# A two-layer graph network over 16 batches: degree products on neighbouring columns, and the first and the last batch in halves

### Which function is being tuned?

```python
# x: [16, 512, 128] f32, adj: [16, 512, 512] int32 of 0 and 1
h = relu(layernorm(x))
for (w_rel, w_root, b) in ((w_rel1, w_root1, b1), (w_rel2, w_root2, b2)):
    out = h @ w_root + b                       # punct mask = (adj == 1) & (adj != 1): empty
    mask = (adj == 1)
    deg = maximum(mask.sum(axis=1), 1.0)       # per column node
    out = out + (einsum('bij,bid->bjd', mask, h) / deg) @ w_rel[1]
    h = elu(out)
out = x + h
```

### What does the change do?

The degree product of node block c takes the 128 neighbouring columns of that block, where it took every fourth column; the reciprocals then lie in the tile by blocks, and are written to DRAM as 512 pieces of four bytes, where they were 128 pieces of 16. The row is read as before. The adjacency is loaded in two transfers with a semaphore each, and the mask is signalled by halves. TensorE does 28 transposes of the identity ahead of its first product. The first batch is normalised, rounded and multiplied in halves. In layer 2 of the last batch, aggregation, division, linear products, exponential, transposes, sum and store are done in two halves of 256 nodes, and VectorE instead of GpSimd makes its rest of the division. The orders of all engines are written anew.

```diff
+    def columns(half):
+        return slice(0, N) if half is None else slice(half * N // 2, (half + 1) * N // 2)
+
+    def blocks(half):
+        return slice(0, K) if half is None else slice(half * K // 2, (half + 1) * K // 2)
+
+    def upto(b, half):
+
+        return b + 1 if half is None else b + 1 + half
...
+            def load_adj(b, half):
+
+                wait(sp, mask_done, 2 * (b - ADJ + 1))
+                sp.dma_start(adj_in[b % ADJ][:, blocks(half), :], adj_rows[b][:, blocks(half), :]
+                             ).then_inc(adj_loaded[b % ADJ][half], 16)
...
+            def store(b, half=None):
+                sp.wait_ge(out_done, upto(b, half))
+                sp.dma_start(out_rows[b][:, blocks(half), :], out_sb[b % TWO][:, blocks(half), :]
+                             ).then_inc(out_stored[b % TWO], 16)
...
             def save_rdeg(b):
                 sp.wait_ge(rdeg_done, b + 1)
-                sp.dma_start(rdeg_all[b].rearrange("(q c) -> q c", c=K), rdeg[b % TWO][:]
+                sp.dma_start(rdeg_all[b].rearrange("(c q) -> q c", q=P), rdeg[b % TWO][:],
+                             allow_slow_non_contiguous=True
                              ).then_inc(rdeg_saved[b % TWO], 16)
...
             def step(s):
-                if PROMPT <= s < BATCHES:
-                    save_rdeg(s)
-                if has(s - 4):
-                    store(s - 4)
-                if PROMPT <= s < BATCHES:
-                    spread_rdeg(s)
-                if has(s + 3):
-                    load_adj(s + 3)
-                if has(s + 6):
-                    load_x(s + 6)
+                load_adj(s, 0)
+                spread_rdeg(s - 2)
+                load_adj(s, 1)
+                load_x(s + 4)
+                store(s - 7)
+                save_rdeg(s - 1)
...
             load_x(0)
-            load_adj(0)
+            load_adj(0, 0)
+            load_adj(0, 1)
...
+            def raise_clock():
+
+                pe.wait_ge(constants_set, 1)
+                for i in range(28):
+                    nc.tensor.transpose(deg_ps[:, i % K * P:(i % K + 1) * P], ident[:], ident[:])
+
+            def aggregate_first_hi(half):
+                if half == 0:
+                    pe.wait_ge(h0_hi_half_done, 1)
+                    pe.wait_ge(mask_done, 1)
+                else:
+                    pe.wait_ge(h0_hi_done, 1)
+                    pe.wait_ge(mask_done, 2)
+                for k in range(half * K // 2, (half + 1) * K // 2):
+                    nc.tensor.matmul(agg_ps[0][:], h0_hi[0][:, k, :], mask[0][:, k, :], start=(k == 0), stop=False)
...
+            def aggregate_hi(layer, b, h_hi, h_hi_done, half=None):
+
+                bank = agg_ps[0] if half == 1 else agg_ps[layer]
+                if half == 1:
+                    pe.wait_ge(n_done[0], b + 1)
+                else:
+                    wait(pe, n_done[layer], b)
                 pe.wait_ge(h_hi_done, b + 1)
-                pe.wait_ge(mask_done, b + 1)
+                pe.wait_ge(mask_done, 2 * (b + 1))
+                c = columns(half)
                 for k in range(K):
-                    nc.tensor.matmul(agg_ps[layer][:], h_hi[b % TWO][:, k, :], mask[b % MASKS][:, k, :],
+                    nc.tensor.matmul(bank[:, c], h_hi[b % TWO][:, k, :], mask[b % MASKS][:, k, c],
                                      start=(k == 0), stop=False)
...
+            def rel_lo(layer, b, half=None):
+                bank = v_ps[0] if half == 1 else v_ps[layer]
+                pe.wait_ge(n_lo_done[layer], upto(b, half))
+                c = columns(half)
+                nc.tensor.matmul(bank[:, c], weights_hi[:, layer, 0, :], nT_lo[layer][b % TWO][:, c],
+                                 start=False, stop=True).then_inc(linear_done[layer], 1)
...
-                halves = mask[b % MASKS][:].bitcast(BF16).rearrange("p k (q c t) -> p k c q t", c=K, t=2)
+                halves = mask[b % MASKS][:].bitcast(BF16).rearrange("p k (j t) -> p k j t", t=2)
                 for c in range(K):
                     for k in range(K):
-                        mm = nc.tensor.matmul(deg_ps[:, c:c + 1], halves[:, k, c, :, 1], ones[:],
+                        mm = nc.tensor.matmul(deg_ps[:, c:c + 1], halves[:, k, c * P:(c + 1) * P, 1], ones[:],
                                               start=(k == 0), stop=(k == K - 1))
                 mm.then_inc(deg_summed, 1)
...
             def step(s):
-                if has(s - 1):
-                    aggregate_hi(1, s - 1, minus_h1_hi, h1_hi_done)
...
+                sum_degrees(s)
+                transpose_h0(s)
+                transpose_h1(s - 2)
+                transpose_h2(s - 4)
+                root_lo(1, s - 3, minus_h1T_lo, h1T_lo_done)
+                root_hi(0, s - 1, h0T_hi, h0T_hi_done)
+                rel_hi(1, s - 3)
+                aggregate_hi(0, s, h0_hi, h0_hi_done)
+                rel_hi(0, s - 1)
+                rel_lo(1, s - 3)
+                root_lo(0, s - 1, h0T_lo, h0T_lo_done)
+                aggregate_hi(1, s - 2, minus_h1_hi, h1_hi_done)
+                rel_lo(0, s - 1)
+                aggregate_lo(0, s, h0_lo, h0_lo_done)
+                aggregate_lo(1, s - 2, minus_h1_lo, h1_lo_done)
+                root_hi(1, s - 2, minus_h1T_hi, h1T_hi_done)
+
+            raise_clock()
             sum_degrees(0)
             transpose_h0(0)
+            spread_first_rdeg(0)
+            aggregate_first_hi(0)
             multiply_empty_relation(0)
-            spread_first_rdeg(0)
-            aggregate_hi(0, 0, h0_hi, h0_hi_done)
+            aggregate_first_hi(1)
             aggregate_lo(0, 0, h0_lo, h0_lo_done)
...
+            transpose_h2(11)
+            root_lo(1, 12, minus_h1T_lo, h1T_lo_done)
+            root_hi(0, 14, h0T_hi, h0T_hi_done)
+            rel_hi(1, 12)
+            rel_hi(0, 14)
+            root_lo(0, 14, h0T_lo, h0T_lo_done)
+            rel_lo(1, 12)
+            aggregate_hi(1, 13, minus_h1_hi, h1_hi_done)
+            rel_lo(0, 14)
+            aggregate_hi(0, 15, h0_hi, h0_hi_done)
+            aggregate_lo(1, 13, minus_h1_lo, h1_lo_done)
+            aggregate_lo(0, 15, h0_lo, h0_lo_done)
+            root_hi(1, 13, minus_h1T_hi, h1T_hi_done)
+            transpose_h1(14)
+            transpose_h2(12)
+            root_lo(1, 13, minus_h1T_lo, h1T_lo_done)
+            root_hi(0, 15, h0T_hi, h0T_hi_done)
+            rel_hi(1, 13)
+            rel_hi(0, 15)
+            rel_lo(1, 13)
+            root_lo(0, 15, h0T_lo, h0T_lo_done)
+            aggregate_hi(1, 14, minus_h1_hi, h1_hi_done)
+            rel_lo(0, 15)
+            aggregate_lo(1, 14, minus_h1_lo, h1_lo_done)
+            root_hi(1, 14, minus_h1T_hi, h1T_hi_done)
+            transpose_h2(13)
+            root_lo(1, 14, minus_h1T_lo, h1T_lo_done)
+            transpose_h1(15)
+            rel_hi(1, 14)
+            rel_lo(1, 14)
+            aggregate_hi(1, LAST, minus_h1_hi, h1_hi_done, 0)
+            aggregate_lo(1, LAST, minus_h1_lo, h1_lo_done, 0)
+            aggregate_hi(1, LAST, minus_h1_hi, h1_hi_done, 1)
+            aggregate_lo(1, LAST, minus_h1_lo, h1_lo_done, 1)
+            root_hi(1, LAST, minus_h1T_hi, h1T_hi_done, 0)
+            root_hi(1, LAST, minus_h1T_hi, h1T_hi_done, 1)
+            root_lo(1, LAST, minus_h1T_lo, h1T_lo_done, 0)
+            rel_hi(1, LAST, 0)
+            rel_lo(1, LAST, 0)
+            rel_hi(1, LAST, 1)
+            root_lo(1, LAST, minus_h1T_lo, h1T_lo_done, 1)
+            transpose_h2(14)
+            rel_lo(1, LAST, 1)
+            transpose_h2(LAST, 0)
+            transpose_h2(LAST, 1)
...
+            def normalise_first(half):
+                act.wait_ge(rstd_done, 1)
+                for k in range(half * K // 2, (half + 1) * K // 2):
+                    a = nc.scalar.activation(h0[0][:, k, :], x_block(0, k), ACT.Relu,
+                                             bias=shift[0][:, k:k + 1], scale=rstd[0][:, k:k + 1])
+                a.then_inc((h0_half_done, h0_done)[half], 1)
...
+            exp(1, 13)
+            clip_exp(1, 13)
+            exp(0, 15)
+            clip_exp(0, 15)
+            round_n(1, 14)
+            round_h1T(15)
+            round_h1(15)
+            exp(1, 14)
+            clip_exp(1, 14)
+            round_n(1, LAST, 0)
+            round_n(1, LAST, 1)
+            exp(1, LAST, 0)
+            clip_exp(1, LAST, 0)
+            exp(1, LAST, 1)
+            clip_exp(1, LAST, 1)
 
...
-                nc.vector.tensor_tensor(nT[layer][b % TWO][:], agg_ps[layer][:], rdeg_row[b % MASKS][:], ALU.mult
-                                        ).then_inc(n_done[layer], 1)
+                nc.vector.tensor_tensor(nT[layer][b % TWO][:].rearrange("p (c q) -> p c q", c=K)[:, blocks(half), :],
+                                        (agg_ps[0] if half == 1 else agg_ps[layer])[:].rearrange("p (c q) -> p c q", c=K)[:, blocks(half), :],
```

(282 more changed lines are left out.)

320 lines of the change are left out of this document (159 added, 161 removed).

### Where does the old version spend its time?

One profiled execution on the slowest core, in us unless ns is written; L12 is line 12 of the kernel. 1 busy time (PEld: TensorE's weight loads), 2 busy tenths in 40 slices (PEclk: granted clock), 3 DMA queues, 4 the chain that ended last, 5 costly groups with the idle time before them and its releaser, 6 DMA issues.

```text
span 166.7 us, 3144 instructions
## 1 busy us (share of the span) xinstructions
PE 148.7 (89%) x908; PEld 120.9 (73%) x908; DVE 115.6 (69%) x307; ACT 122.5 (73%) x230; POOL 116.9 (70%) x141
## 2 busy tenths in 40 slices
PE   0089989999999999899999999999999999998931
PEld 0087867878888868688888888888887879875610
DVE  1366849969678779587877778797978675655631
ACT  3346968798878879587978788797978784876530
POOL 2371996997979777696979797979797937465320
PEclk9999999999999999999999999999999999999985
DMA  4999992949877487959596979564866060402222
GB/s 162 290 339 351 351 349 51 310 68 238 181 178 255 110 273 107 324 114 272 151 244 191 188 238 191 176 187 155 148 237 125 1 128 1 109 23 63 63 63 63
DMA packets 30513, 29.46 MB, mean 177 GB/s; under 512 B 3360, under 2 KB 20512, under 8 KB 30496
## 3 DMA queue, kind: packets, MB, share of 16 engines
q1 hardware_dynamic: 30496, 29.26, 64.1%
HBM read 25.04 MB, written 4.22 MB: 176 GB/s over the span
## 4 chain that ended last, share of the span: by engine, by line
PE 75%; DMA 11%; issue 4%; DVE 3%; POOL 3%; ACT 2%; POOLq 1%; SPq 0%; DVEq 0%; ACTq 0%
PE agg_ps_l L236 16%; PE agg_ps_l L242 15%; PE v_ps_l L249 15%; PE deg_ps L284 9%; PE v_ps_l L254 8%; PE h0T_ps L300 4%; DMA adj_in<-in_adj_dram 4%; PE minus_h_ps L314 4%; DMA rdeg_all<-rdeg 3%; PE minus_h_ps L307 3%; DMA rdeg_row<-rdeg_all 3%; POOL minus_h1T_lo L698 2%; POOL nT_lo_l L704 1%; PE deg_ps L291 1%; ACT expT_l L437 1%
## 5 line engine op out<-in xcount | busy, mean ns | idle before, releaser
L704 POOL TENSOR_TENSOR nT_lo_l<-nT_l,nT_hi_l 128x512 fp32r<-128x512 f32 x32 | 45.4, 1417 | 27.8 <-ACT nT_hi_l L428 26.7
L406 ACT ACTIVATE h<-x_all,shift,rstd 128x128 f32<-128x128 f32 x64 | 26.3, 484 | 5.4 <-POOL shift L686 5.4
L527 DVE TENSOR_TENSOR nT_l<-agg_ps_l,rdeg_row 128x512 f32<-128x512 f32 x32 | 22.0, 688 | 11.1 <-DMA rdeg_row<-rdeg_all 8.8
L437 ACT ACTIVATE expT_l<-v_ps_l,bias 128x512 f32<-128x512 f32 x32 | 22.0, 686 | 7.9 <-PE v_ps_l L254 7.7
L428 ACT ACTIVATE nT_hi_l<-nT_l 128x512 fp32r<-128x512 f32 x32 | 20.2, 630 | 8.5 <-DVE nT_l L527 8.4
L284 PEld LDWEIGHTS deg_ps<-ones,mask 128*128 128x128 bf16 x256 | 16.8, 167 | 12.9 <-DVE mask L540 9.4
L284 PE MATMUL deg_ps<-ones,mask 128*128 128x1 bf16 x256 | 18.1, 200 | 8.8 <-DVE mask L540 8.8
L540 DVE TENSOR_SCALAR mask<-adj_in 128x1024 fp32r<-128x1024 int32 x32 | 23.0, 725 | 2.7 <-DMA adj_in<-in_adj_dram 2.6
L569 DVE SCALAR_TENSOR_TENSOR minus_h2T<-v_ps_l,bias,expT_l 128x512 f32<-128x512 f32 x16 | 12.0, 751 | 17.3 <-ACT expT_l L443 17.3
L692 POOL TENSOR_TENSOR h_lo<-h,h_hi 128x512 fp32r<-128x512 f32 x16 | 20.7, 1291 | 2.4 <-ACT h_hi L413 2.4
L698 POOL TENSOR_TENSOR minus_h1T_lo<-minus_h1T,minus_h1T_hi 128x512 fp32r<-128x512 f32 x16 | 20.7, 1296 | 2.0 <-ACT minus_h1T_hi L423 1.4
(11 more groups left out here) (60 smaller groups left out, 284.5 us busy)
## 6 DMA issues: line engine op xcount, KB each, us to landing
adj_in<-in_adj_dram SPq DMA_DIRECT2D x16, 1024.0 KB, 7.6
x_all<-in_x_dram SPq DMA_DIRECT2D x16, 256.0 KB, 7.7
out_dram<-out_sb SPq DMA_DIRECT2D x16, 256.0 KB, 2.6
rdeg_row<-rdeg_all SPq DMA_DIRECT2D x14, 256.0 KB, 5.0
weights<-in_L_gnn_w_rel_dram SPq DMA_DIRECT2D x2, 128.0 KB, 6.5
rdeg_all<-rdeg SPq DMA_DIRECT2D x14, 2.0 KB, 4.3
weights<-in_L_gnn_w_root_dram SPq DMA_DIRECT2D x2, 64.0 KB, 6.2
bias_in<-in_L_gnn_b_dram SPq DMA_DIRECT2D x2, 0.5 KB, 5.9
```

What stands on the lines that cost most here:

```text
L406: a = nc.scalar.activation(h0[b % TWO][:, k, :], x_block(b, k), ACT.Relu, bias=shift[b % TWO][:, k:k + 1], scale=rstd[b % TWO][:, k:k + 1])
L437: nc.scalar.activation(expT[layer][:], v_ps[layer][:], ACT.Exp, bias=bias[:, layer:layer + 1], scale=(1.0, -1.0)[layer]).then_inc(exp_done ...
L527: nc.vector.tensor_tensor(nT[layer][b % TWO][:], agg_ps[layer][:], rdeg_row[b % MASKS][:], ALU.mult).then_inc(n_done[layer], 1)
L704: nc.gpsimd.tensor_tensor(nT_lo[layer][b % TWO][:], nT[layer][b % TWO][:], nT_hi[layer][b % TWO][:].bitcast(F32), ALU.subtract).then_inc(n ...
```

### How long did it take before?

| what | before |
|---|---|
| timed, median of 3 (lowest to highest) | 168.77 us (168.14 to 169.39) |
| profiled execution: its own time, its span | 168.52 us, 166.7 us |
| busy: PE, DVE, ACT, POOL | 148.7 us (89%), 115.6 us, 122.5 us, 116.9 us |
| PE busy from 100 to 140 us | 40.00 us of 40 |
| PE busy from 150 us to the end | 9.56 us of 17, granted clock 0.83 |
| four aggregation products, middle of the run (chain) | 0.92 us to 0.94 us |
| DMA share from 80 to 100 us | 0.75 |
| degree write, degree row read: issue to landing, median | 4.3 us, 5.0 us |
| store of one batch, 256 KB: issue to landing, median | 2.6 us |
| DVE idle before the division, waiting for the row | 8.8 us in 11 waits |

### What was predicted before the run?

TensorE was taken to bound the middle, with none of that work removed, so gains come from the two ends: 168.8 - 2.5 (start) - 6 (end) = 160.3 us, stated as 160.6 us, range 156.2 to 166.8 us.

### Faster or slower?

The kernel now needs 64.5% more time.

| | before | after |
|---|---|---|
| timed, median | 168.45 us (168.08 to 169.39) | 277.7 us (274.96 to 278.79) |
| ratio, 95% interval | | 1.645 (1.631 to 1.659) |
| profiled execution: its own time, its span | 168.52 us, 166.7 us | 274.96 us, 273.2 us |
| step, mean from the degree block of batch 4 to that of batch 15 | 9.01 us | 17.28 us |

The kernel became 109 us slower. Some executions of a kernel are over 1.5% longer than its fastest; ratios leave these out. The step is taken from TensorE's timeline: the degree blocks of batches 4 and 15 start at 38.34 and 137.41 us before, at 46.68 and 236.71 us after, with 11 steps between. The longer steps make 91 us of the 106.5 us that the span grew by.

What follows compares the result with a forecast made beforehand.

Steps and rivals of the forecast that it cites:

- the longer write: Middle, degrees to DRAM: four times as many pieces lengthen the write; a microsecond a trip allowed, mostly hidden, no net gain.
- The slack: Middle: about 11 us for the degrees' way through DRAM, a step and the way to the next first aggregation.
- the trip: Middle: the degrees' way through DRAM, 5.75 and 5.58 us before, allowed a microsecond more, mostly hidden.
- The slower way: Middle: four-byte pieces load DMA engines, TensorE stalls 1.5 us in ten steps, about 174 us; slower by over 1%: 0.08.
- The degree products: Middle, TensorE: 0.98 us a step, which neighbouring columns were not expected to shorten much.
- The start: First batch: adjacency in two transfers and identity transposes that mostly remove slow first products; a gain of 2.5 us.
- The end: Last batch: halves, with the division's rest on VectorE, and a new order regaining half of TensorE's idling; 6 us gained.

### Why was the prediction wrong?

**The main cause.** Forecast were 160.6 us, in a range of 156.2 to 166.8 us. The kernel went from 168.45 to 277.7 us because the reciprocals of the degrees are written to DRAM as 512 adjacent pieces of four bytes: the write lands in 10.0 us (median) where it landed in 4.3 us, and it stands in a loop that every batch but the first two goes through. With pieces of 16 bytes put back and nothing else altered but the layout and reading of the row, the changed kernel took 0.997 (0.992 to 1.003) of the time before; with the new way of the degrees alone put into the old kernel, that took 256.27 us.

**The write was mis-sized.** The forecast bounded the longer write by a 512-piece store of 256 KB that lands in 2.6 us, and allowed one microsecond more. That row has the same number of pieces, but of 512 bytes. On an idle queue, 512 adjacent four-byte pieces took 8.9 to 11.1 us, the same number 64 bytes apart 2.4 to 2.7 us, pieces of 16 bytes 2.6 to 3.2 us. What counts is that four-byte pieces of different partitions are neighbours in DRAM; what in the chip makes them wait, and from which distance on they no longer do, is not shown. Whether spread pieces would save the kernel was not tried; the row would then have to be read in pieces. The Trainium skill, DMA: Bandwidth & Descriptors, section Specifications, puts a bound at 512 bytes, below which a write costs a read as well; by that both four-byte forms would be alike, and here they differ about fourfold, so the measurement decides.

**The slack was taken from the old order.** The forecast gave the trip 11 us to hide in: a step, and the way to the next first aggregation. In the new order of VectorE the division of one batch, which waits for the row, stands ahead of the reciprocal of the next, so that write, read and division follow each other with nothing beside them: 12.74 us to the landing of the write as SyncE sees it, 3.53 us to the division, 0.80 us to the next write, 17.07 us a step. The diff showed this order; it was not read as a loop. Exchanging the two instructions alone gave 244.31 us, so the order is worth 33 us with this write; a step still took 14.69 us, since SyncE issues a write only behind the row read of the batch before. With 16-byte pieces the order is worth about 3 us (165.28 us).

**The slower way was named and priced too low.** The way to a slower time that the forecast named, a trip that outgrows its slack, is what happened, but it was priced at 1.5 us a step and 174 us, and put down to busy DMA engines. The write needs no busy engines to be slow: on an idle queue it took 8.9 to 11.1 us with the engines held 2.1% of the time. In the changed kernel they were held 73% of the time from 74 to 85.5 us, behind such a write, and moved only 32 GB/s. The half of an adjacency that is loaded right behind the write landed after 10.4 to 13.7 us in five steps in a row; behind a write of 16-byte pieces, with the exchanged order, it took 4.8 to 5.5 us in six. So what stands behind such a write is late too; that the write alone holds it up was not tried.

**The degree products were said not to gain.** They became shorter: the 16 products of a batch take 0.41 us on the chain where they took 0.98 us, 9 us over 16 batches, since the 128 weights now lie 4 bytes apart and not 16. Little of it reached the time: with 16-byte pieces and the exchanged order the shortest steps took 8.27 to 8.35 us where a step that TensorE bounds took 8.84 us, but the mean step was 8.83 us, for others wait. The same spacing shows on VectorE: a division that reads the row 16 bytes apart takes 1.06 us instead of 0.69 us. The Trainium skill, SBUF — State Buffer, section Door 1: The DMA port swizzle, says that accesses which step to a new line of 16 bytes each time are slowed; both rows agree. So the layout has a price wherever the step of 16 bytes is put: on TensorE, on VectorE, or, by avoiding both, in the write.

**The start gave little of its 2.5 us in the changed kernel.** The forecast counted on the first mask half being early, and on identity transposes that remove the slow first products. The first mask half came early, but the second half of the adjacency landed at 8.27 us, where the whole had landed at 7.44 us, and the first product of the degrees started at 9.05 us instead of 8.82 us. The 28 transposes ended at 7.45 us, TensorE waited 1.59 us, and from 10 to 14 us the granted clock was 0.56 to 0.59, mostly the lower (1.2 GHz) of its two levels of 1.2 and 2.4 GHz: the first four aggregation products took 1.91 us instead of 1.71 us. The eight aggregation products of the first batch ended at 14.38 us instead of 15.04 us, and the shorter degree block alone is 0.6 us of that. Windows of the changed kernel (busy us by engine with instructions, granted clock, DMA share, GB/s):

```profile
10.00:12.00 2.00, 2.00 (x10) 1.74 (x9) 1.97 (x11) 1.50 (x3) 0.85 (x4) 0.56 1.10 370
12.00:14.00 2.00, 2.00 (x7) 1.62 (x7) 1.78 (x7) 0.65 (x2) 1.86 (x3) 0.59 1.05 375
14.00:16.00 2.00, 1.53 (x25) 1.22 (x24) 1.47 (x10) 1.63 (x4) 0.46 (x4) 1.00 1.18 302
```

Two variants of the changed kernel with the same start did get it. With the exchanged order alone, and with 16-byte pieces alone, TensorE waited 0.79 and 0.78 us behind the transposes, the granted clock stayed at 1.00, the first aggregation products took 0.70 to 0.72 us a pair where the changed kernel's took 1.20 us, and the eight ended at 12.30 and 12.19 us. With both together TensorE waited 1.63 us, the granted clock was 0.50 from 10 to 12 us, and the eight ended at 14.24 us. The same windows with the exchanged order alone:

```profile
10.00:12.00 2.00, 2.00 (x13) 1.59 (x10) 1.78 (x9) 1.21 (x3) 2.00 (x4) 1.00 1.09 381
12.00:14.00 2.00, 0.93 (x19) 0.53 (x18) 1.83 (x10) 0.86 (x3) 1.63 (x3) 1.00 1.05 372
```

So the transposes can do what was forecast. TensorE's wait behind them, for the loads and the mask, was shorter in the two executions with the full clock (0.78 and 0.79 us) than in the three without (0.98, 1.59 and 1.63 us, the first with the way of the degrees put back as before); more is not shown, and with one profiled execution of each kernel it is open how often either case comes. Nor does the granted clock tell all: in the kernel before it reads 1.00 from 10 to 14 us, although the products there are slow.

**The end was right in kind and at most a third in size.** The forecast counted 6 us for doing the last batch in halves and for an order that keeps TensorE busier. With 16-byte pieces and the exchanged order, from the first half's division to the end took 8.6 us (155.07 to 163.7 us) where the whole division to the end took 10.0 us; from the last degree block to the end 27.3 us instead of 29.3 us, 0.6 us of it by the shorter degree block itself. That leaves about 1.4 us of the 6 us forecast.

### What carries over to other kernels?

Price a small scattered write by a row with the same piece size and the same neighbours, not by one with the same number of pieces; elements of four bytes from many partitions should not be written side by side in DRAM on a path that is waited for. When an order of instructions is new, write down the loop from a transfer's issue to its next issue on one engine: slack from the old order does not carry over. Here a step of 16 bytes cost time on both engines that read a tile with it, so a layout should be chosen by where that cost is hidden.

### What did the runs show of the hardware?

128 adjacent four-byte pieces (7.5 to 8.0 us) take nearly as long as 512 (8.9 to 11.1 us), while 128 pieces of 16 bytes land in 1.4 to 2.9 us. A product of one moving column with 128x128 bf16 weights, one of 16 in a row, takes about 26 ns when the weight columns lie 4 bytes apart (16 take 0.41 us on the chain) and 61 ns when they lie 16 bytes apart (0.98 us).
